# Patch embedding, attention and a routed MLP on one core: constant products, position product and tile order of the head

**Profiler page.** The page is one execution under the profiler, slowest core; times in us unless marked ns, Lnnn a source line. Parts: engine busy times, 40 slices in busy tenths (PEclk is TensorE's granted clock), DMA queues, the critical chain, the costliest instruction groups (busy, mean ns, idle before and its releaser), DMA issues.

```text
span 113.7 us, 3427 instructions
## 1 busy us (share of the span) xinstructions
PE 100.4 (88%) x1337; PEld 84.5 (74%) x1337; DVE 61.8 (54%) x194; ACT 41.0 (36%) x94; POOL 25.6 (23%) x50
## 2 busy tenths in 40 slices
PE   6999978789989999989999999999999579999600
PEld 2288856468868999956999987978969479998400
DVE  0010097768999697989965542634435533644420
ACT  0050318498996243439163540240150500220000
POOL 6000025710013028320020110230411500320431
PEclk9999999999999999999999999999999999999996
DMA  3999599999999999999990596997999400010010
GB/s 72 335 379 391 147 328 466 438 415 438 444 398 432 432 326 248 372 444 404 427 415 40 117 398 272 303 415 285 421 349 425 190 10 0 6 44 0 6 34 30
DMA packets 6245, 31.53 MB, mean 277 GB/s; under 512 B 1598, under 2 KB 2897, under 8 KB 4690
## 3 DMA queue, kind: packets, MB, share of 16 engines
q1 hardware_dynamic: 4082, 28.62, 64.9%
q10 hardware_dynamic: 1856, 2.13, 5.4%
q0 software_dynamic: 288, 0.53, 1.3%
HBM read 30.74 MB, written 0.79 MB: 277 GB/s over the span
## 4 chain that ended last, share of the span: by engine, by line
PE 35%; issue 30%; DVE 12%; POOL 9%; ACT 5%; DMA 3%; POOLq 3%; DVEq 0%
PE bank L729 8%; PE bank L959 7%; PE bank L765 7%; POOL out L538 4%; PE bank L922 4%; POOL rstd L495 4%; PE bank L839 3%; DMA embed_rows<-embed_rows_d 3%; DVE uT L1044 2%; ACT uT L601 2%; POOLq L564 1%; PE bank L862 1%; DVE w_room L1048 1%; ACT w_room L604 1%; PE bank L743 1%
## 5 line engine op out<-in xcount | busy, mean ns | idle before, releaser
L959 PE MATMUL bank<-xc,slots 128*64 128x64 f32 x704 | 22.0, 223 | 0.0
L959 PEld LDWEIGHTS bank<-xc,slots 128*64 128x64 f32 x704 | 21.6, 138 | 0.4
L992 PE MATMUL bank<-slots,v 128*64 128x256 f32 x176 | 21.8, 381 | 0.0
L702 ACT ACTIVATE v<-v 128x256 f32<-128x256 f32 x24 | 9.2, 416 | 27.4 <-DVE v L1295 27.4
L495 POOL TENSOR_TENSOR rstd<-vare,minus_half 128x1 f32<-128x1 f32 x14 | 8.4, 600 | 42.0 <-DVE vare L1039 42.0
L992 PEld LDWEIGHTS bank<-slots,v 128*64 128x64 f32 x176 | 15.1, 137 | 3.4
L765 PE MATMUL bank<-w_room 128*128 128x512 f32 x54 | 13.1, 397 | 0.2 <-POOL w_room L502 0.2
L729 PE MATMUL bank<-slots 128*128 128x256 f32 x48 | 12.7, 428 | 0.0
L729 PEld LDWEIGHTS bank<-slots 128*128 128x128 f32 x48 | 10.4, 220 | 2.3 <-DMA slots<-patchesT_d 0.6
L765 PEld LDWEIGHTS bank<-w_room 128*128 128x128 f32 x54 | 9.8, 188 | 2.7 <-issue 0.6
L1319 DVE SCALAR_TENSOR_TENSOR rotary<-bank,wt,rotary 128x256 f32<-128x256 f32 x6 | 2.9, 484 | 14.0 <-PE bank L992 14.0
(11 more groups left out here) (136 smaller groups left out, 142.4 us busy)
## 6 DMA issues: line engine op xcount, KB each, us to landing
slots<-expert_w_d SPq DMA_DIRECT2D x11, 2048.0 KB, 15.3
ninth<-expert_w_d SPq DMA_DIRECT2D x1, 2048.0 KB, 10.1
slots<-patchesT_d SPq DMA_DIRECT2D x6, 256.0 KB, 5.5
slots<-embed_wT_d ACTq DMA_DIRECT2D x6, 128.0 KB, 4.6
slots<-uv_wT_d ACTq DMA_DIRECT2D x1, 640.0 KB, 7.8
slots<-uv_wT_d SPq DMA_DIRECT2D x1, 512.0 KB, 4.4
slots<-o_wT_d SPq DMA_DIRECT2D x1, 512.0 KB, 5.0
rotary<-expert_b_d SPq DMA_DIRECT2D x2, 256.0 KB, 11.2
```

The lines of the kernel that those rows point to most:

```text
L702: act.activation(hid[:, p % 2, blocks, side(n)], hid[:, p % 2, blocks, side(n)], ACT.Relu)\
L959: mm = pe.matmul(hid_bank(n, c // 4)[at:at + P // 2, c % 4 * CHUNK:(c % 4 + 1) * CHUNK], w1(n)[:, k, c * P + at:c * P + at + P // 2], xc[: ...
L992: mm = pe.matmul(yc_bank(p)[side(n), :], hid[:, p % 2, c, side(n)], w2(2 * p + n)[:, c, :], start=(c == 0), stop=(c == DK - 1))
```

**Starting point.**

| what | value |
|---|---|
| timed runs, us | 115.45, 119.17, 119.58 (median 119.17) |
| profiled execution, its own time | 115.49 us |
| its span | 113.7 us |
| busy, us | TensorE 100.4, its weight load 84.5, VectorE 61.8, ScalarE 41.0, GpSimd 25.6 |
| mean granted TensorE clock | 0.992 |
| DMA | 31.53 MB, mean 277 GB/s |

**Computes.**

```python
h   = patches @ W.T + b + pos_emb                  # 512 x 768 times 768 x 256
xn  = layernorm(h) * ln_w + ln_b
u, v, base = split(silu(xn @ uv_w.T + uv_b))       # 512, 512 and 128 columns
q, k = rope(base * gamma + beta)                   # two sets of gamma, beta
att = relu(q @ k.T / sqrt(128) + bias) ** 2        # inside one image
h   = layernorm(2 * h + (u * (att @ v)) @ o_w.T + o_b)
e, p = argmax and max of softmax(h @ gate_w.T)     # 8 experts
h   = layernorm(h + p * (relu(h @ w1[e] + b1[e]) @ w2[e] + b2[e]))
```

**Modification.** The constant products take a broadcast constant of the program (1.0 in bfloat16) in place of the tile `ones`, wait for nothing and are nine. The transfer of the position rows is issued behind the third slice of patches, and the position product stands ahead of the last slice of tiles 0 and 1. The rest of tile 3's embedding goes ahead of turning 0. On VectorE, the addition of tile 3 stands ahead of tile 2's shift, and the second half of the lower part of v's weights behind tile 3's moments.

```diff
-WARMUP = 7
+WARMUP = 9
...
         def _(sp):
-            sp.dma_start(embed_rows[:, :], embed_rows_d).then_inc(in_embed_rows, 16)
             for k in range(FK):
                 sp.dma_start(x_in[:, k, :], xT[:, k, :]).then_inc(in_x[k], 16)
+                if k == PHASE_K:
+                    sp.dma_start(embed_rows[:, :], embed_rows_d).then_inc(in_embed_rows, 16)
...
-            pe.wait_ge(made_const, 1)
-            keep_busy(WARMUP, bank[5])
-            pe.wait_ge(in_embed_rows, 16)
-            pe.matmul(pos_bank, token_pos, pos_and_b, start=True, stop=True).then_inc(pos_done, 1)
+            ready_made = nc.const_aps.tensor(1.0, (P, P), BF16)
+            for _ in range(WARMUP):
+                pe.matmul(bank[5][:, :], ready_made, ready_made.unsqueeze(1).to_broadcast([P, 4, P]), start=True,
+                          stop=True)
...
                     embed(t, k)
+            pe.wait_ge(in_embed_rows, 16)
+            pe.matmul(pos_bank, token_pos, pos_and_b, start=True, stop=True).then_inc(pos_done, 1)
             pe.wait_ge(in_x[FK - 1], 32)
             embed(0, FK - 1)
             embed(1, FK - 1)
...
             rest_of_embedding(2)
+            rest_of_embedding(3)
             turn_xn(0)
-            rest_of_embedding(3)
             turn_xn(1)
             turn_xn(2)
...
             lower_uv(0, slice(E_DIM, 2 * E_DIM), 1, uv_lo_v)
+            add_pos(3)
             shift1(2)
-            lower_uv(1, slice(E_DIM, 2 * E_DIM), 1, uv_lo_v)
-            add_pos(3)
             first_moments1(3)
             last_moments(3)
+            lower_uv(1, slice(E_DIM, 2 * E_DIM), 1, uv_lo_v)
             lower_uv(slice(0, HK), slice(2 * E_DIM, UV), 2, uv_lo_base)
             shift1(3)
```

**Forecast.** TensorE was taken to bound the head; the changes at the start and in the turnings summed to 0.4 to 0.7 us saved, an earlier clock rise up to 2 us more. Forecast 115.0 us, range 112.8 to 119.0.

**After the run.** Slower: a run takes 3.3% more time than it did.

| what | before | after |
|---|---|---|
| timed runs, us | 115.45 to 119.58, median 117.67 of 4 | 119.26 to 120.47, median 119.49 of 4 |
| profiled execution, its own time | 115.49 us | 119.26 us |
| its span | 113.7 us | 117.5 us |
| mean granted TensorE clock | 0.992 | 0.973 |

The ratio after to before is 1.033, 95% interval 1.022 to 1.045: slower by 3.3%. It compares executions without disturbance, and so leaves out those of the kernel before at 119 us (by the two medians of the table the difference is 1.5%); what these are is part of what follows.

A forecast was written before the change was run, and what follows sets the result against it.

The forecast's parts named there:

- From there to 33.2 us TensorE hardly idles, and the rotary chain moves with it: Head, after tile 3's turning at about 22.7 us: TensorE stays busy to 33.2 us, so 0.4 to 0.7 us is saved.
- The size of the start: Start of the head: embedding up to 0.4 us earlier, position product about 0.45 us, tile 0 ready 0.25 us later.
- the 0.7 us idle forecast behind them: Start of the head: TensorE idle some 0.7 us between the constant products and the patches.
- The clock as the larger unknown: TensorE's level at the start: 1.2 GHz, then 2.4 GHz; an earlier rise would save up to 2 us more.
- The turnings: Head: turning 0 moves from 17.18 to about 18.4 us, tile 3's from 23.19 to about 22.7.
- the 0.98 us wait: Head: TensorE's wait for tile 3's turning in the kernel before, forecast to vanish.
- The strongest way to the other side: Start: the 0.7 us gap keeps the slow level some 3 us longer, turning 0 late, about 121.5 us; slower 0.08.

The follow-up runs named there:

- the new start alone: Kernel before with the nine constant products, later position rows' transfer and later position product, tile 3's order as before: 117.71 us.
- the new order alone: Kernel before with tile 3's embedding ahead of turning 0 on TensorE and its addition ahead of tile 2's shift on VectorE: 115.54 us, ratio 1.002.

**Why the prediction was wrong.**

**The main cause of the outcome.** The change made the kernel slower by 3.3% because TensorE ran out of instructions. The fetch of its next 16 KB came behind the 2 MB load of the ninth expert's weights, started at 67.0 us instead of 63.5 (whether it stood in line or was asked for late, the trace doesn't say), and held up the first output product by 2.93 us; behind that gap the granted clock was about 0.5 for 3.4 us, and the 32 records of the product took 5.36 us instead of 3.65. Together that is 4.6 us; a gap of 0.93 us in expert 2 comes on top, and the head's lead of about 1.4 us and a later gap that was 0.75 us shorter go off, which leaves the 3.8 us by which the span grew. Three runs bear on it. Adding 1.3 us of useless work on VectorE, with TensorE's program untouched, brought the changed kernel from 119.5 to 114.9 us (from 1.033 to 1.002 of the old kernel). Holding the ninth load until expert 2's hidden product had ended, one wait on a DMA queue, brought it to 114.35 us (1.000); but there the clock had fallen in the head, and so late a TensorE escapes the large gap with or without the held load. The same wait in the old kernel met a head that came to expert 2 at 60.1 us, earlier than the changed one (60.8), and the fetch ran at 62.8 us with no gap behind it.

What the change raised is most likely how often this happens. Of 30 executions of the old kernel 9 took more than 118 us, and the seven of them whose clock was recorded have a mean granted clock of 0.967 to 0.973, as the changed kernel (0.973); of the changed kernel's four all took more than 119.

**"From there to 33.2 us TensorE hardly idles, and the rotary chain moves with it", and so the end.** This is the step that failed. The head did come out 1.38 us ahead at the scores (32.17 us against 33.55), about twice the upper end of the 0.4 to 0.7 us forecast, but I summed up to 33 us and carried the result to the end unchanged. The rest of the kernel is no fixed tail: expert 2 did not get past its 13th to 15th record before a fetch had come; that fetch began at 59.1 to 59.9 us in all eight profiles, as the transfers of the first eight experts' weights ran dry, and in the three profiles with that gap it went on at 61.6 to 62.4 us however early it began (60.08, 60.83 and 60.88 us). A lead is cut there; worse, the ninth load's issue comes 0.92 us after TensorE's arrival whatever the gap, and so gets ahead of the next fetch. The rows of before had the sign of it: a gap of 1.90 us on "issue" inside the fifth pair's turning, where the program has no wait. The prediction left it out.

**The size of the start: the patches up to 0.4 us earlier, the position product 0.45 us.** The constant products began 0.21 us earlier (0.84 us against 1.05), not 0.5, and the 0.7 us idle forecast behind them did not come: the embedding began at 4.63 us instead of 5.54. But the position product took 0.69 us, and TensorE idled 0.33 us for patches ahead of that. The lead of 1.38 us did not come from the schedule in the main. By the rate of the records, products ran at the 1.2 GHz level until 9.4 us in the first trace of the old kernel, in the changed kernel until 5.3. An old head whose clock rose at 3.9 us began the scores at 31.43 us, 0.7 us ahead of the changed head and 0.8 us ahead of the new start alone (32.22 us, rise at 4.7). The two old heads put a microsecond at the lower level at about 0.4 us (2.12 us between 3.9 and 9.4); by that estimate the new start costs about 0.5 us at a like level.

**The clock as the larger unknown.** This was right as a doubt and wrong in its sign for the result. The four profiles with the new start rose at 4.7 to 6.8 us, of the four with the old start three rose at 8.6 to 9.4 and one at 3.9. So the early rise was likelier with the new start, a lead of 1.3 to 1.5 us over the first old trace came with it in three of the four, and it was the lead that lost the race. That the new start causes the early rise is likely on eight profiles, not shown.

**The turnings.** The waits went as I said in part: tile 3's turning followed the v product without the 0.98 us wait. But I missed that the wait for tile 2 would grow from 0.42 to 1.37 us, since tile 3's records were no longer there to fill it. With rises at 9.4 us in both, the new order alone began the scores at 33.19 us against 33.55, 0.36 us sooner, just under the lower end of the forecast; its ratio of times is 1.002 (0.996 to 1.008), so nothing of it reaches the end. The Trainium skill, page "TensorE: Matmul & The Clock Gate", section "What's actually happening", says that the array is throttled by default and that activity lifts this. One trace agrees: with the ninth load held, the changed kernel's clock fell to 0.50 behind the 1.37 us wait and cost it 1.1 us up to the scores, while the three other profiles with the same wait kept it.

**The strongest way to the other side** named a slow start and 121.5 us. The time came near it (119.5), by another way: the start was fast.

**The range** (112.8 to 119.0 us) missed by 0.5 us. The old kernel's executions at 119 us were taken as noise of the clock's start; holding the ninth load in the old kernel gave 113.4 to 114.9 us in 4 runs, against 9 of 30 above 118 us without. That they are the same lost race is likely, and none of them was profiled.

**What to carry to other kernels.**

A gap on "issue" in the middle of a product without waits may be a fetch of instructions: look for the 16 KB packet in the instruction queue's rows, and for the bulk load issued ahead of it. Before forecasting that a lead in the head reaches the end, look for what doesn't move with it, the end of a saturated stretch of transfers above all, and for loads that do move and may get in front of something small. A bulk load that is needed late (here over 20 us later) is worth holding until the fetch is through: in the old kernel 4 of 4 executions then stayed below 115 us, against 9 of 30 above 118 us without, a sign but no proof.

**What the runs showed of the hardware that was not expected.**

- An instruction packet of 16 KB took about 1.05 us once it ran, but its start slipped from 63.5 to 67.0 us when the 2 MB load was issued 1.36 us sooner. Between 62.7 us and 61.8 us of that load's issue the gap went from 0.36 to 2.65 us.
- TensorE went on 1.4 to 1.5 us after the end of such a packet in the gaps that were looked at. The old kernel with the held load had 2.5 us of such gaps in four pieces, and still took 114.60 us.
- A gap of 2.93 us at 69 us was followed by 3.4 us at about half clock. A wait of 1.37 us in a thin stretch at 18 us was followed by one in one profile of the four that had it.
- Useless work of 1.3 us in the critical chain made a kernel 4.6 us faster.
